# Row statistics ahead of the edge lists, keys spread through memory, slots ahead of the place table, node gathers inside a chunk

## The edit

In the first block the loads of x are issued ahead of the edge lists'; VectorE's conversion of the edge lists moves from before the statistics into step 0 of the loop. The keys are no longer spread over the partitions by a matmul with ones and a copy, but written to memory and read back with a broadcast. The search begins at step 8 of the loop in place of 2. In the second block the degree check and the slots' parts come before the place table. In the last one the gather of a node block is issued after 8 of a chunk's 16 gathers, and no longer after the 16. The diff, cut (lines taken out of one place and put in another are shown once where they go):

```diff
-            SEARCH = 2 + -(-NB // 4) + 2
+            BEGIN = 8
+            SEARCH = BEGIN + -(-NB // 4) + 2
 # SyncE, first block
                 for k in range(2):
                     sp.dma_start(en[:, k, :, :], edges[...]).then_inc(o["in"], 16)
+                sp.wait_ge(x_zero, 1)
+                for c in range(NC):          # was after the loads and fills of src and dst
+                    sp.dma_start(X[:, c * C:c * C + full, :], by_block(x[r0:r0 + full * P, :])).then_inc(x_in[c], 16)
...
                     sp.dma_start(krow[0:1, :].unsqueeze(2), DSTF[...][:, :, 0:1]).then_inc(s["keys"], 16)
+                sp.wait_ge(s["keys"], 16)
+                sp.dma_start(KEY[:], krow[0:1, :]).then_inc(s["keys"], 16)
+                sp.wait_ge(s["keys"], 32)
+                sp.dma_start(kall[:, :], KEY[:].partition_broadcast(P)).then_inc(s["keys"], 16)
 # VectorE, first block, ahead of the statistics
-                dve.wait_ge(l_in, 32)
-                for k in range(2):
-                    nc.vector.tensor_copy(eif[:, k, :], ei[:, k, :]).then_inc(l_ok, 1)
                 for c in range(NC):
                     dve.wait_ge(x_in[c], 16 if c < NC - 1 else 32)
...
                 def search(t):
-                    if t == 2:
+                    if t == 0:
+                        dve.wait_ge(l_in, 32)
+                        for k in range(2):
+                            nc.vector.tensor_copy(eif[:, k, :], ei[:, k, :]).then_inc(l_ok, 1)
+                    if t == BEGIN:
+                        dve.wait_ge(s["keys"], 48)
                         dve.wait_ge(s["iota"], 1)
                         dve.wait_ge(wt_ok, 6)
-                    for b in range(4 * (t - 2), min(4 * (t - 1), NB)):
+                    for b in range(4 * (t - BEGIN), min(4 * (t - BEGIN + 1), NB)):
...
-                dve.wait_ge(s["pk_ok"], 1)
-                slink(nc.vector.tensor_copy(kall[:, :], pk[:, :]))
 # TensorE, first block
-                pe.wait_ge(s["ones"], 1)
-                pe.wait_ge(s["keys"], 16)
-                nc.tensor.matmul(pk[:, :], onesr[0:1, :], krow[0:1, :], start=True, stop=True, skip_group_check=True).then_inc(s["pk_ok"], 1)
 # VectorE, second block: now between the counts' check and the place table, was behind the table
                 TS(rbad[:, 2:3], rbad[:, 1:2], float(RK), None, ALU.is_gt).then_inc(o["badp"], 1)
+                link(nc.vector.memset(deg[:, :], 0.0))
...
+                link(TT(hi[:, :, :], hi[:, :, :], slots[:, :, :], ALU.add))
+                dve.sem_inc(s["masked"], 1)
                 dve.wait_ge(o["rs_ps"], 1)
 # GpSimd, last block
                     for j in range(CT):
+                        if j == CT // 2 and c >= 2:
+                            gather_nodes(c - 2)
                         nc.gpsimd.indirect_dma_start(row_buf[:, q, j, :], None, TAB, ...).then_inc(got[q], 16)
...
                 for c in range(CHUNKS):
                     gather_chunk(c)
-                    if c >= 2:
-                        gather_nodes(c - 2)
```

More of the change, by code:

```diff
@@ L116, in build @@
     XN = dram("xn_table", [NP, D])
+    KEY = dram("key_row", [ET * P // 512])
     XP = dram("x_padded", [NP, D])
@@ L205, in build @@
         pcn = ps(cst, "ps_node_counts", [P, 512])
-        prs, pk = pcn[:, 256:384].rearrange("p (a b) -> p a b", b=64), pcn[:, 64:64 + KEYS]
+        prs = pcn[:, 256:384].rearrange("p (a b) -> p a b", b=64)
         with ExitStack() as st:
@@ L254, in build @@
             kall = sb(st, "keys_spread", [P, KEYS])
-            onesr = sb(st, "ones_row", [1, P])
             dcol = sb(st, "node_ids", [P, NB])
@@ L265, in build @@
             dhi = sb(st, "dst_high_onehot_a", [P, 2, J, HB], BF16)
-            s = {k: sem(f"search_{k}") for k in ("keys", "ones", "pk_ok", "iota", "off", "fine", "ch", "rs", "rs_out", "end")}
+            s = {k: sem(f"search_{k}") for k in ("keys", "iota", "off", "fine", "ch", "rs", "rs_out", "end")}
             run_in = [sem(f"search_run{i}") for i in range(4)]
@@ L282, in _ @@
                     sp.dma_start(en[:, k, :, :], edges[k:k + 1, :].rearrange("k (c t p) -> t (k c) p", p=P, c=TC)).then_inc(o["in"], 16)
+                sp.wait_ge(x_zero, 1)
+                for c in range(NC):
+                    r0, r1 = c * C * P, min((c + 1) * C * P, N)
+                    full = (r1 - r0) // P
+                    sp.dma_start(X[:, c * C:c * C + full, :], by_block(x[r0:r0 + full * P, :])).then_inc(x_in[c], 16)
+                    if full < C:
+                        sp.dma_start(X[0:LAST, NB - 1, :], x[(NB - 1) * P:N, :]).then_inc(x_in[c], 16)
                 full_e = (ET - 1) * P
@@ L289, in _ @@
                 sp.dma_start(DST[E:ET * P, :], fill[0:ET * P - E, 1:2]).then_inc(list_pad, 16)
[L290 to L296, removed]
                 sp.wait_ge(list_pad, 16 * 6)
@@ L394, in _ @@
                 nc.vector.memset(tail[:, 1:2], float(NP - 1)).then_inc(tail_ok, 1)
-                nc.vector.memset(onesr[:, :], 1.0).then_inc(s["ones"], 1)
                 nc.vector.memset(ends[:, :], float(E)).then_inc(s["end"], 1)
@@ L905, in _ @@
                 TS(rbad[:, 2:3], rbad[:, 1:2], float(RK), None, ALU.is_gt).then_inc(o["badp"], 1)
+                link(nc.vector.memset(deg[:, :], 0.0))
+                dve.wait_ge(s["rn_in"], 16)
+                link(TT(deg[:, 0:NB], rn[:, :], rs[:, :], ALU.subtract))
+                dve.wait_ge(s["chk_in"], 32)
+                link(TT(ea[:, :], ea[:, :], eb[:, :], ALU.is_gt))
+                link(nc.vector.tensor_reduce(bad[:, 0:1], ea[:, :], AX, ALU.max))
+                link(nc.vector.tensor_reduce(bad[:, 1:2], deg[:, 0:NB - 1], AX, ALU.max))
+                link(TT(bad[0:LAST, 1:2], bad[0:LAST, 1:2], deg[0:LAST, NB - 1:NB], ALU.max))
+                link(TS(bad[:, 1:2], bad[:, 1:2], float(SLOT), None, ALU.is_gt))
+                TT(bad[:, 2:3], bad[:, 0:1], bad[:, 1:2], ALU.max).then_inc(s["badp"], 1)
+                dve.wait_ge(slot_in, 16 * NB)
+                link(nc.vector.memset(slots[:, NB:2 * NPAIR, :], 0.0))
+                link(nc.vector.tensor_copy(sint[:, :, :], slots[:, :, :]))
+                link(TS(sint2[:, :, :], sint[:, :, :], 7, None, ALU.logical_shift_right))
+                link(nc.vector.tensor_copy(hi[:, :, :], sint2[:, :, :]))
+                link(TS(sint2[:, :, :], sint[:, :, :], P - 1, None, ALU.bitwise_and))
+                link(nc.vector.tensor_copy(lo[:, :, :], sint2[:, :, :]))
+                link(TT(slots[:, :, :], kio[:, :].unsqueeze(1).to_broadcast([P, 2 * NPAIR, SLOT]),
+                        deg[:, :].unsqueeze(2).to_broadcast([P, 2 * NPAIR, SLOT]), ALU.is_ge))
+                link(TS(slots[:, :, :], slots[:, :, :], 64.0, None, ALU.mult))
+                link(TT(hi[:, :, :], hi[:, :, :], slots[:, :, :], ALU.add))
+                dve.sem_inc(s["masked"], 1)
                 dve.wait_ge(o["rs_ps"], 1)
@@ L933, in _ @@
                 olink(TS(ident4[:, :], ident[:, :], 1.0 / PLACE, None, ALU.mult))
[L934 to L944, removed]
                 dve.wait_ge(s["badr"], 1)
                 link(nc.vector.tensor_copy(slow[0:1, 0:1], bad[0:1, 3:4]))
[L948 to L959, removed]
             @block.scalar
```

## The computation

```python
xn = _layernorm(x)
x = x + gnn(xn, src, dst) + mix(xn)
# gnn: mean of xn[src] over the edges of each dst, relu([xn, mean] @ W + b), rows divided by their norm
# mix: q, k, v = xn @ w_qkv; k and v normed per head; dots = k^T v; out = (q @ dots / N) @ w_out + b_out
h = _layernorm(x) @ W_gat                       # 4 heads x 4 experts
e = leaky_relu(a_src[s] + a_dst[t])             # over the router's edges s -> t
alpha = exp(e - max_t e) / sum_t exp(e - max_t e)
scores = layernorm(segment_sum(h[s] * alpha, t) + b_gat) -> mean over heads
g = softmax(top2(scores))
x = x + sum_e g[e] * (gelu(xn2 @ W1[e] + b1[e]) @ W2[e] + b2[e])
```

## The kernel as it stood

| | |
|---|---|
| time, median of 3 | 3188.6 us (3187.03 to 3189.3) |
| the profiled execution: time, span | 3194.25 us, 3192.5 us |
| busy: PE, DVE, ACT, POOL | 73%, 61%, 29%, 65% |
| granted clock of TensorE, mean | 0.851 |
| chain that ended last: POOL, issue, DVE | 25%, 8%, 1% of the span |
| L1605 gathers of table rows | 800, 960 ns each |

### Its profile

The page is one execution under the profiler, slowest core; times in us unless marked ns, Lnnn a source line. Parts: engine busy times, 40 slices in busy tenths (PEclk is TensorE's granted clock), DMA queues, the critical chain, the costliest instruction groups (busy, mean ns, idle before and its releaser), DMA issues. The chain is left out here.

```text
span 3192.5 us, 52306 instructions
## 1 busy us (share of the span) xinstructions
PE 2335.9 (73%) x16355; PEld 1738.3 (54%) x16355; DVE 1948.5 (61%) x4246; ACT 927.4 (29%) x1591; POOL 2078.8 (65%) x2094
## 2 busy tenths in 40 slices
PE   1678863688888888888884996665677766766773
PEld 0344442465665556655563664654556655555663
DVE  4777669788888888888882225514433344443335
ACT  1233320433333333333330112223222233322222
POOL 0124334477777777777775777577777777777773
PEclk7789885799999999999997997587888888888886
DMA  9302320211111111111114221132222222222222
GB/s 239 128 31 78 52 29 12 31 39 39 29 39 40 33 38 28 40 40 34 37 30 118 63 61 26 8 77 37 43 36 44 43 35 43 43 41 37 43 44 36
DMA packets 193359, 155.34 MB, mean 49 GB/s; under 512 B 95662, under 2 KB 167594, under 8 KB 193085
## 3 DMA queue, kind: packets, MB, share of 16 engines
q1 hardware_dynamic: 116253, 102.06, 12.5%
q0 software_dynamic: 67776, 43.36, 8.7%
q10 hardware_dynamic: 9216, 8.58, 0.9%
HBM read 121.69 MB, written 40.20 MB: 51 GB/s over the span
## 5 line engine op out<-in xcount | busy, mean ns | idle before, releaser
L1002 POOL DMA_INDIRECT router_src_sorted<-edge_src,edge_place x768 | 854.0, 1112 | 267.1 <-issue 246.9
L1605 POOL DMA_INDIRECT gather_rows<-router_table,gather_index x800 | 768.3, 960 | 244.6 <-issue 243.6
L1211 PE MATMUL ps_sums<-x_parts,counts 128*128 128x512 f16 x2450 | 632.4, 398 | 1.7 <-DVE sums L1114 1.7
L1638 PE MATMUL ps_hidden<-x1n_cols,w_sb 128*128 128x256 f32 (+1 forms) x1600 | 401.7, 416 | 299.3 <-ACT hidden L1674 293.2
L1638 PEld LDWEIGHTS ps_hidden<-x1n_cols,w_sb 128*128 128x128 f32 x1600 | 335.6, 215 | 361.6 <-ACT hidden L1674 302.3
L1162 ACT CAST counts<-ps_counts 128x800 f16<-128x800 f32 x400 | 329.7, 825 | 505.7 <-PE ps_counts L1199 504.3
L1211 PEld LDWEIGHTS ps_sums<-x_parts,counts 128*128 128x128 f16 x2450 | 313.9, 142 | 153.8 <-issue 33.2
L1725 DVE TENSOR_TENSOR slot_scores<-node_rows,slot_mask 128x328 f32<-128x328 f32 (+1 forms) x25 | 12.4, 496 | 589.0 <-DMA node_rows<-router_rows_sorted,router_starts 589.0
L1199 PE MATMUL ps_counts<-high_onehot,low_onehot 128*128 128x100 bf16 x3200 | 226.1, 217 | 179.6 <-DVE high_onehot L62 176.2
L1653 PE MATMUL ps_expert_out<-w_sb,hidden 128*128 128x256 f32 x1568 | 357.3, 381 | 0.0
L1653 PEld LDWEIGHTS ps_expert_out<-w_sb,hidden 128*128 128x128 f32 x1568 | 299.7, 191 | 51.0
(11 more groups left out here) (299 smaller groups left out, 3719.2 us busy)
## 6 DMA issues: line engine op xcount, KB each, us to landing
dst_low_spread<-router_dst_low SPq DMA_DIRECT2D x128, 256.0 KB
gather_rows<-router_table,gather_index POOLq DMA_INDIRECT x800
router_src_sorted<-edge_src,edge_place POOLq DMA_INDIRECT x768
router_rows_sorted<-gather_rows SPq DMA_DIRECT2D x50, 160.0 KB, 3.6
neighbour_sum<-sums SPq DMA_DIRECT2D x50, 128.0 KB, 3.0
xn_table<-x_rows SPq DMA_DIRECT2D x7, 896.0 KB
x_rows<-x_padded ACTq DMA_DIRECT2D x7, 896.0 KB, 13.7
neigh_rows<-neighbour_sum SPq DMA_DIRECT2D x49, 128.0 KB
```

The source lines that it names most:

```text
L1002: nc.gpsimd.indirect_dma_start(SL, bass.IndirectOffsetOnAxis(ap=at_, axis=0), what, None, bounds_check=CHUNKS * ROWS - 1, oob_is_err=False ...
L1211: mm = nc.tensor.matmul(pm[:, j, :], at[:, q, :, j * HB + k], xhl[:, k, :], start=k == 0, stop=k == NB - 1)
L1605: nc.gpsimd.indirect_dma_start(row_buf[:, q, j, :], None, TAB, bass.IndirectOffsetOnAxis(ap=ix[:, c, j:j + 1], axis=0)).then_inc(got[q], 16)
L1638: mm = nc.tensor.matmul(phid[:, g % 4, (t % 2) * W * P:(t % 2) * W * P + n], w1s[:, k, t // FT, (t % FT) * P:(t % FT + 1) * P], XT[:, k, m ...
```

## Forecast, written ahead of the run

The prediction took an engine waiting on the longest path at three ends of barriered blocks as the bound; 26 + 7 + 10 = 43 us off 3188.6 gave 3146 us, range 3136 to 3164.

## On the chip

Faster: a run takes 1.3% less time than it did.

The kernel after took 3147.0 us (median of 4 runs, 3142.5 to 3158.6) against 3188.95 us (4 runs): 42 us less, a ratio of 0.987 with a 95% interval of 0.9837 to 0.9903. The two profiled executions are further apart, 3192.5 and 3141.3 us of span, 51.2 us; the profiled execution of before was 5 us above its median, that of after among its quickest.

What follows compares the result with a forecast made beforehand.

Steps and rivals of the forecast that it cites:

- The head: First block up to the loop: x's last rows at about 40 us, statistics ending 2 to 3 later; loop about 26 us earlier.
- the conversions in step 0: First block's loop: the two conversions (1.91 us) go into step 0, paid for by the keys' product and copy leaving the path.
- the search's keys: First block's loop: keys have eight steps to arrive; the search's result, stored with four steps left instead of ten, is in time.
- The second block: Between counts' check and slots: 6.8 us of small place-table operations run under TensorE's turns and ScalarE's copies, gaining 7 us.
- The last block: End of last block: next-to-last node rows, asked for eight gathers earlier, come 10 us sooner; the whole tail moves by 10 us.
- The step that failed: Last block, apart from its end: GpSimd's number of gathers is unchanged, so no cost was set against the 10 us.
- The way to a slower kernel: Last block: GpSimd stands 2 us in each of 48 chunks, 96 us, giving 3242 us; chance of slower 0.04.
- The loop was held constant: First block's loop: the search does the same work six steps later; the sum holds no term for the loop.

## Review

### Why the time was met although one step of the prediction failed

**The main cause** of the 42 us is that VectorE no longer waits for the edge lists before it takes the statistics of x. In the profile before it stood 27.9 us for their landing and the loop started at 98.7 us; after, the statistics start at 23.2 and the loop at 67.5, 31.2 us sooner. With only the conversions put back ahead of the statistics the loop started at 97.5 and the kernel took 3182.6 us in place of 3147.0. With only the loads put back, lists ahead of x, the loop started at 77.0 and the kernel took 3159.9 us: 9.5 us of the head come from x being first in the queue, once VectorE doesn't wait for the lists.

**The head was forecast to gain 26 us; it gained 31.2.** The mechanism was right, its size too small. I put x's last rows at about 40 us, with the statistics ending 2 to 3 us behind. SyncE's issues of x now ended at 25.6 us and no longer at 38, and the statistics ran unbroken to 39.3: VectorE's own work set their end, not the landing. That is 29.4 us of the 31.2. The other 1.8 are the keys' product and copy, which no longer stand ahead of the loop. I had set them against the conversions in step 0; those cost nothing that shows, as the loop's second copy on ScalarE follows its first by 9.7 us, and by 9.9 before.

**The forecast that the search's keys, now sent through memory, arrive in time, and that its later result is still stored in time, held.** The last DMA of the keys was issued at 93.93 us and the search took them up at 112.66, without a wait of VectorE for them; the store of the result was issued at 375.94, and the second block began at 405.70. With the late search put into the kernel before by itself, the stretch from the last product to the second block stayed at 12.1 us. The 14.2 us that it takes in the kernel after come from the mix matrix's last products, 5.58 us for 16 matmuls against 3.72. The kernel before with nothing but the new gather order, whose search is early, has 5.74 us there and a stretch of 14.4.

**The second block was forecast to gain 7 us; it gained 7.5.** The small operations that build the table of places for the router's edges stood between the counts' check and the slots' parts, 6.8 us; they now run while TensorE turns the slots and ScalarE copies them out. This is the only edit in that block, and its length was 112.3 us in all five profiles that have the edit and 119.8 or 119.9 in the three that don't.

**The last block was forecast to gain 10 us; it gained nothing.** The forecast was that node rows asked for eight gathers earlier move the whole end forward by 10 us. The end did shrink: behind the start of the last table gather 13.1 us less remained, as VectorE is at the next-to-last rows while GpSimd still gathers. The step that failed is the one that let the rest of the block stand because the number of gathers is unchanged. The number is, their length isn't. Once a pair, a table gather that starts during VectorE's product of node rows (1.52 us) is held and ends about 0.82 us behind it. With the node rows asked for behind a chunk, the gather started mostly 0.7 to 1.2 us into the product; asked for amid a chunk, the rows are used half a microsecond sooner, and it mostly started 0.1 or 0.6 to 0.7 us into it. The 800 table gathers took 781.3 us in place of 768.3, and the stretch up to the last of them was 13.5 us longer. Put into the kernel before by themselves, the requests amid the chunks changed nothing (3188.65 against 3187.9 us, ratio 0.9996 to 1.0021). Made so in the last chunk alone of the kernel after, they kept the short end (32.0 us), the 800 gathers took 768.8 us, and the last block took 1085.2 us, against 1096.2 after and 1095.8 before: 10.6 us less than before, which is what had been forecast. Why the rows are used sooner when they are asked for amid a chunk stays open.

**The way to a slower kernel** was that GpSimd would stand at each chunk, because the store of the chunk before hasn't landed when its node rows are asked for, for 96 us in all. It didn't come: the node gathers start 0.30 us behind the gather before them, as all others do, up to the last one, which waits 4.23 us (4.64 before).

**The loop was held constant; it wasn't.** It took 340.3 us in the profile before and 324.0 in the one after. How much of that the change brings stays open. Kernels with an early search had 340.3 and 330.6 us, those with a late one 324.0, 327.2, 331.3, 332.7, 333.1 and 334.6. The late search alone gave a ratio of 0.9971 to 1.0001, so it may be worth up to 9 us or nothing. Of the measured 42 us the other stretches of the two profiles give about 35 (31.2 in the head and 7.5 in the second block, less 2.1 between loop and second block, 1.5 in the third block and 0.4 in the last), which leaves some 7 us for the loop and for scatter. The sum of 43 us thus met the 42 partly by luck: a term of 10 that came to nothing was made up by 5 more in the head and by a loop that was shorter on average.

### What to carry to other kernels

An in-order engine that waits for one transfer holds back all work behind it, so look first at which of its instructions takes the wait, and move the work whose data lies ready ahead of it; here the new order of the loads brought at most 1.2 us while the engine still waited, and the new order of its own program 30 once the loads were reordered too. A request moved earlier in a loop also moves its consumer against everything that runs beside it. Where only the end of a loop gains from that, change only its last turn, and compare the mean length of each repeated instruction, not its count, between the two profiles.

### What the hardware showed that was not expected

- A table gather on GpSimd that starts under VectorE's product of node rows, both inputs of which lie in SBUF, ends 0.81 or 0.82 us behind that product in all eight profiles, whenever under the product it starts. With what smaller operations add, the table gathers lost 12 to 27 us, depending on a shift of half a microsecond.
- The first block's loop has two paces. With the same work in them, twelve steps took 81 us at a granted clock of 1.00 in some profiles and 94 us at a mean of 0.82 to 0.85 in others, with kernels of the same loop code among both. In the slow pace every second group of eight matmuls took 4.2 to 5.8 us and the others 3.60, in the fast one each took 3.60. The Trainium skill, TensorE: Matmul & The Clock Gate, section "Part 1: The HAM clock gate", names two levels, 1.2 and 2.4 GHz, set by how busy the array has been. The rows agree with that in kind; which pace an execution gets, none of them tells in advance.
